# Inverse roots by steps on VectorE, masks added by TensorE, the state norm behind its input product, and the last layer tile by tile, in an eight-core two-block transformer kernel

**Trace summary.** The page is one execution under the profiler, slowest core; times in us unless marked ns, Lnnn a source line. Parts: engine busy times, 40 slices in busy tenths (PEclk is TensorE's granted clock), DMA queues, the critical chain, the costliest instruction groups (busy, mean ns, idle before and its releaser), DMA issues. The chain is left out here.

```text
span 285.4 us, 5199 instructions; the slowest of 8 cores (277.7 to 285.4 us)
## 1 busy us (share of the span) xinstructions
PE 250.3 (88%) x1738; PEld 188.5 (66%) x1748; DVE 182.0 (64%) x474; ACT 155.9 (55%) x449; POOL 168.0 (59%) x213
## 2 busy tenths in 40 slices
PE   6879899999999999999979987979579988857784
PEld 2645576776788988898647966545458765446653
DVE  2898964554965666658866756877674537944332
ACT  3755665533664454443634871647955782759321
POOL 3799843622475564877799473458876513983230
PEclk9999965555999999999997999988979999999999
DMA  5999900000000000000010000030000000030001
GB/s 129 312 343 340 319 12 2 0 2 0 3 0 3 0 2 0 0 2 1 1 28 9 2 0 2 0 75 19 21 0 2 0 2 0 0 76 2 2 0 37
DMA packets 3514, 12.50 MB, mean 44 GB/s; under 512 B 416, under 2 KB 1696, under 8 KB 2848
## 3 DMA queue, kind: packets, MB, share of 16 engines
q1 hardware_dynamic: 3344, 12.04, 13.7%
q10 hardware_dynamic: 144, 0.13, 0.1%
HBM read 10.33 MB, written 0.26 MB: 37 GB/s over the span
## 5 line engine op out<-in xcount | busy, mean ns | idle before, releaser
L695 POOL TENSOR_TENSOR low<-low,wqk 128x256 f32<-128x256 f32 (+1 forms) x48 | 35.1, 742 | 23.9 <-PE ps L1159 16.0
L865 ACT ACTIVATE low<-ps 128x256 f32<-128x256 f32 (+1 forms) x48 | 18.5, 386 | 32.4 <-POOL low L695 20.3
L613 POOL TENSOR_TENSOR rings<-rings,pack_attention 128x512 f32<-128x512 f32 x16 | 20.5, 1281 | 22.5 <-ACT rings L830 22.3
L1686 DVE SCALAR_TENSOR_TENSOR low<-low,ps 128x256 f32<-128x256 f32 (+1 forms) x48 | 20.0, 417 | 20.9 <-ACT wqk L866 20.3
L1146 PE MATMUL ps<-xt,gate_w 128*128 128x256 f32 (+1 forms) x96 | 30.2, 397 | 0.1
L724 POOL TENSOR_TENSOR qr<-rope_a,rope_b 128x512 f32<-128x512 f32 x16 | 21.0, 1319 | 15.0 <-DVE ss L1860 15.0
L1147 PE MATMUL ps<-xt,up_w 128*128 128x256 f32 (+1 forms) x96 | 29.5, 389 | 0.0
L1159 PE MATMUL ps<-down_w,low 128*128 128x128 f32 (+1 forms) x192 | 27.5, 277 | 2.1 <-POOL low L695 2.1
L1159 PEld LDWEIGHTS ps<-down_w,low 128*128 128x128 f32 (+1 forms) x192 | 26.2, 191 | 4.6 <-POOL low L695 2.2
L738 POOL TENSOR_TENSOR rings<-rings,wmax 128x512 f32<-128x512 f32 x16 | 17.0, 1062 | 18.9 <-DVE wmax L1884 18.9
L821 ACT ACTIVATE rings<-ps,maxes 128x128 f32<-128x128 f32 x64 | 19.5, 367 | 14.3 <-DVE maxes L1560 14.2
(11 more groups left out here) (254 smaller groups left out, 593.3 us busy)
## 6 DMA issues: line engine op xcount, KB each, us to landing
pack_layer<-in_layer SPq DMA_DIRECT2D x2, 1557.0 KB, 28.6
down_w<-in_down_w SPq DMA_DIRECT2D x1, 1536.0 KB, 20.8
vte<-vt SPq DMA_DIRECT2D x12, 128.0 KB, 2.4
gate_w<-in_gate_w SPq DMA_DIRECT2D x1, 1408.0 KB, 12.4
up_w<-in_up_w SPq DMA_DIRECT2D x1, 1408.0 KB, 16.2
pack_rear<-in_rear SPq DMA_DIRECT2D x1, 840.0 KB, 20.7
pack_attention<-in_attention SPq DMA_DIRECT2D x1, 690.0 KB, 7.7
qr<-in_rope SPq DMA_DIRECT2D x1, 512.0 KB, 22.0
```

The source lines that it names most:

```text
L613: G.tensor_tensor(p_cur[:, q % 2], pt[:, q % 2], key_before[:].unsqueeze(1).to_broadcast([P, 4, P]), ALU.mult).then_inc(a_cur, 1)
L695: G.tensor_tensor(hid[0:n, k % 2, :], sil[0:n, k % 2, :], up[0:n, k % 2, :], ALU.mult).then_inc(m_hid, 1)
L865: A.activation(sil[0:n, k % 2, :], ps[0:n, k % 2, 0:TH], ACT.Tanh, scale=0.5)
L1686: V.scalar_tensor_tensor(sil[0:n, k % 2, :], sil[0:n, k % 2, :], 1.0, ps[0:n, k % 2, 0:TH], ALU.add, ALU.mult).then_inc(m_silu, 1)
```

**Old kernel.**

- time, median of 3 runs: 289.86 us (289.25 to 290.71)
- the profiled execution: time, span of its slowest core: 287.23 us, 285.4 us
- TensorE matmul busy: 250.3 us (88%), 1738 instructions
- TensorE weight load busy: 188.5 us (66%)
- VectorE busy: 182.0 us (64%), 474 instructions
- ScalarE busy: 155.9 us (55%), 449 instructions
- GpSimd busy: 168.0 us (59%), 213 instructions

**Computes.**

```python
def _local_attention(q, k, v):            # 16 heads of 8, window 128
    scores = einsum('bhnqd,bhnkd->bhnqk', qb, kb) * scale
    scores = where((dist > 0) & (dist <= w) & (k_gpos >= 0), scores, NEG)
    return einsum('bhnqk,bhnkd->bhnqd', softmax(scores), vb)
...
lscores = where(lat_allowed, einsum('bhsd,bhld->bhsl', rq, rk) * lscale, NEG)   # 4 heads, 64 latents
lat_out = einsum('bhsl,bhld->bhsd', softmax(lscores), rv)
...
# state-space stage, u = layernorm(x)
Bu = einsum('btd,nd->btn', u, B_w)
h = ifft(K_hat * fft(Bu)).real            # a causal recurrence along the tokens
y = einsum('btn,dn->btd', h, C_w) + D * u
...
def _layer(x, wqkv, qs, ksc, wo, lg, lb, w1, b1, w2, b2):   # twice, 8 heads of 64, window 64
    q, k, v = split(shift_token(x) @ wqkv)
    q = l2norm(q) * qs
    k = l2norm(k) * ksc
    q, k = rotary_xpos(q, k)
    x = x + local_attention(q, k, v) @ wo
    h = layernorm(shift_token(x)) * lg + lb
    a, g = split(h @ w1 + b1)
    return x + (a * gelu(g)) @ w2 + b2
...
x = x + attn(layernorm(x)); x = x + moe(layernorm(x)); x = x + ssm(layernorm(x)); x = x + ffn(layernorm(x))
```

**Patch.**

- The inverse root of the squared norms of queries and keys: from one power on GpSimd to 11 dependent small operations on VectorE (a start from the bits, then two correction steps), twice for each part. The queries are scaled on GpSimd, the keys on VectorE as before.
- The own-block mask of the first 8 pairs and the latent mask: from VectorE to a bf16 product of the identity and the mask that starts the accumulation on TensorE. The bf16 masks and identity come packed from the host, so that no cast is made.
- The sum of the latent probabilities comes from a column of ones beside the values, in the product that makes the output.
- The mean of the state norm is taken out of the weight (once, `centre` times `bw2`), the transposes read the rows before the norm, and the inverse deviation is multiplied in after the input product.
- In the last part the work from `wo` to the store is done for one tile and then the other, in banks of their own.
- The load of ScalarE's Gelu table in parts 0 and 3 stands ahead of the use; the zero products stand at other places, and all lists of places are new.

```diff
+LAST = 3
+ROOT_STEPS = 11
 WARM_UP = 11
...
-    "root": [[83, 88], [106, 109], [114, 120], [130, 132]],
...
+    "q_scaled": [[89, 93], [107, 109], [115, 119], [131, 132]],
...
+    "root": [[166, 167, 168, 170, 172, 176, 178, 179, 180, 181, 183, 185, 188, 190, 192, 193, 194, 195, 196,
+        197, 198, 199], [229, 230, 232, 233, 234, 235, 236, 237, 238, 239, 240, 243, 244, 246, 247, 248,
+        249, 250, 251, 252, 253, 254], [262, 263, 265, 266, 267, 268, 269, 270, 274, 275, 276, 281, 283,
+        284, 285, 286, 287, 288, 290, 291, 292, 293], [320, 321, 322, 323, 324, 325, 326, 327, 328, 329,
+        330, 331, 332, 334, 335, 336, 337, 338, 339, 340, 341, 342]],
...
-ZEROS_IN_PAIR = [2, 1, 1, 2, 0, 0, 3, 2, 3, 0, 0, 0, 0, 0, 0, 1, 0, 0, 0, 0, 0, 0, 0, 2, 0, 0, 2, 0, 0, 0, 0, 0]
-ZEROS_IN_LAYER = [[0, 0, 0, 0, 1, 0, 0, 1], [0, 0, 0, 0, 0, 0, 0, 0], [0, 0, 0, 0, 3, 0, 3, 2], [3, 0, 1, 2, 0, 3, 0, 3]]
+ZEROS_IN_PAIR = [3, 1, 0, 0, 0, 2, 1, 0, 0, 0, 0, 0, 1, 1, 0, 0, 0, 0, 0, 0, 0, 0, 0, 0, 0, 0, 0, 0, 0, 0, 0, 0]
+ZEROS_BEFORE_PAIR = [0, 0, 1, 0, 0, 0, 2, 1, 0, 0, 0, 1, 1, 0, 0, 0, 1, 0, 0, 0, 0, 0, 0, 0, 0, 0, 0, 0, 0, 0, 0, 0]
+ZEROS_IN_LAYER = [[0, 0, 0, 0, 0, 2, 1, 1], [0, 1, 0, 1, 0, 0, 2, 2], [0, 1, 0, 0, 0, 1, 2, 3], [0, 1, 2, 1, 1, 1, 2, 0]]
...
-    "gelu_set": [[226], [206], [227], [225]],
...
+    "gelu_set": [[160], [228], [210], [224]],
...
-                  ("own_half", P, 2), ("lat_mask", P, NT * NLAT), ("lat_valid", P, NT), ("rout_w", 32, P),
+                  ("own_half", P, 2), ("lat_mask", P, NT * NLAT // 2), ("ident_bf", P, P // 2), ("cur_mask", P, P // 2), ("lat_valid", P, NT), ("rout_w", 32, P),
...
+        def ff_tiles(j, piece):
+
+            return (0, 2) if j < LAST else (piece, piece + 1)
...
+        def ff_bank(j, piece):
+
+            return bank(j, 3) if j < LAST else 4 + 2 * piece
...
-            def root(j, t):
-
-                pool.wait_ge(d["parts"], at(j, "parts", 2 * t + 2))
-                c = slice(16 * t, 16 * t + 16)
-                need(mark(G.tensor_scalar(inv[:, j, c], ss[:, j, c], 1e-24, None, ALU.max)))
-                G.tensor_tensor(inv[:, j, c], inv[:, j, c], minus_half[:], ALU.pow).then_inc(d["root"], 1)
+            def scaled_queries(j, t):
+
+                u = 2 * t
+                pool.wait_ge(d["root"], at(j, "root", ROOT_STEPS * (t + 1)))
+                pool.wait_ge(d["rot"], at(j, "rot", u + 1))
+                q = qr[:, u, :].rearrange("p (h k) -> p h k", h=8)
+                G.tensor_tensor(q, q, inv[:, j, 8 * u:8 * u + 8].unsqueeze(2).to_broadcast([P, 8, W]),
+                                ALU.mult).then_inc(d["q_scaled"], 1)
...
+                for _ in placed(s, ACT_AT["s_centre"]):
+
+                    act.wait_ge(b_made, 1)
+                    A.copy(bw2[:], ps[:, bank(0, 3), 0:P]).then_inc(b_centred, 1)
...
+                if qb == 0:
+                    if p == 0:
+                        wait_loaded(pe, "attention")
+                    T.matmul(both[:, :, P:2 * P], ident_bf, cur_mask.unsqueeze(1).to_broadcast([P, 2, P]),
+                             start=True, stop=False, skip_group_check=True)
                 for a in range(2):
                     u = 4 * (r // 4) + a
                     last = T.matmul(both[:, a, (0 if qb else P):2 * P], qk[slot, u, qb * P:(qb + 1) * P].bitcast(F32R),
-                                    qk[slot, u + 2, first:(qb + 1) * P].bitcast(F32R), start=True, stop=(qb == 0),
...
+            def zeros_before(p):
+
+                if ZEROS_BEFORE_PAIR[p]:
+                    if pair_done_for(p):
+                        pe.wait_ge(a_probs, pair_done_for(p))
+                    full_array_work(pair_bank(p), ZEROS_BEFORE_PAIR[p])
...
+                    for a in range(2):
+                        T.matmul(ps[:, a, :].rearrange("p (t h l) -> p t h l", t=2, h=LH), ident_bf,
+                                 lat_mask[:, 2 * a:2 * a + 2].unsqueeze(2).to_broadcast([P, 2, LH, NLAT]),
+                                 start=True, stop=False, skip_group_check=True)
                     for t in range(NT):
                         last = T.matmul(ps[:, t // 2, (t % 2) * 256:(t % 2 + 1) * 256], rqt[:, t * P:(t + 1) * P],
-                                        rk_bd[:].rearrange("p h l -> p (h l)"), start=True, stop=True)
+                                        rk_bd[:].rearrange("p h l -> p (h l)"), start=False, stop=True,
+                                        skip_group_check=True)
                     last.then_inc(l_scores, 1)
...
+                for _ in placed(s, PE_AT["s_centre"]):
+
+                    wait_loaded(pe, "rear")
+                    pe.wait_ge(centre_ready, 1)
+                    pe.wait_ge(a_out, NT)
 
                 for h in range(NH):
                     for _ in placed(s, PE_AT["s_made"][h]):
 
-                        pe.wait_ge(s_xn, h + 1)
+                        pe.wait_ge(m_added, TT * NE * (h + 1))
                         if h:
                             pe.wait_ge(x3_ready, h)
+                        else:
+                            pe.wait_ge(b_centred, 1)
                         for i in range(2):
-                            last = T.transpose(ps[:, bank(h, 3), i * P:(i + 1) * P], xn_ssm[:, 2 * h + i, :], ident[:])
+                            last = T.transpose(ps[:, bank(h, 3), i * P:(i + 1) * P], x[:, 2 * h + i, :], ident[:])
...
-                for _ in placed(s, PE_AT["wo"][j]):
-
-                    pe.wait_ge(d["ot"], at(j, "ot", WH))
-                    for i in range(2):
-                        t = 2 * h + i
+                for p in placed(s, PE_AT["wo"][j]):
+
+                    a, b = ff_tiles(j, p)
+                    pe.wait_ge(d["ot"], at(j, "ot", 2 * b))
+                    if j == LAST:
+                        pe.wait_ge(x4_ready, 1)
+                    for i in range(a, b):
                         for n in range(NP):
-                            last = T.matmul(ps[:, bank(j, 3), i * P:(i + 1) * P], ot[h][:, n, i * P:(i + 1) * P], wo[l][:, n, :],
-                                            start=(n == 0), stop=(n == NP - 1))
+                            last = T.matmul(of_wo(j, p, i), ot[h][:, n, i * P:(i + 1) * P],
+                                            wo[l][:, n, :], start=(n == 0), stop=(n == NP - 1))
                     last.then_inc(d["wo"], 1)
...
-                for _ in placed(s, PE_AT["ga"][j]):
-
-                    pe.wait_ge(d["f_cols"], j + 1)
+                for p in placed(s, PE_AT["ga"][j]):
+
+                    cols = ff_cols(j, p)
+                    pe.wait_ge(d["f_cols"], j + p + 1)
                     for c in range(3):
                         lo, n = H_CHUNKS[c]
-                        last = T.matmul(gate_part(j, c), w1[l][:, HID + lo:HID + lo + n], hn, start=True, stop=True)
-                        if c == 1:
+                        last = T.matmul(gate_part(j, p, c), w1[l][:, HID + lo:HID + lo + n], hn[:, cols],
+                                        start=True, stop=True)
+                        if c == (2 if j == LAST else 1):
                             last.then_inc(d["ga"], 1)
                     for c in (2, 0, 1):
                         lo, n = H_CHUNKS[c]
-                        last = T.matmul(value_part(j, c), w1[l][:, lo:lo + n], hn, start=True, stop=True)
+                        last = T.matmul(value_part(j, p, c), w1[l][:, lo:lo + n], hn[:, cols], start=True, stop=True)
                         if c != 0:
...
-                prev = both[:, :, 0:P] if p // 8 else never[:].unsqueeze(1).to_broadcast([P, 2, P])
                 V.copy_predicated(both[:, :, P:2 * P], take_prev[:].unsqueeze(1).to_broadcast([P, 2, P]),
-                                  prev).then_inc(a_picked, 1)
+                                  both[:, :, 0:P]).then_inc(a_picked, 1)
 
             def local_max(p):
 
-                dve.wait_ge(a_picked, p + 1)
+                if p < 8:
+                    dve.wait_ge(a_scores, p + 1)
+                else:
+                    dve.wait_ge(a_picked, p - 7)
...
                 dve.wait_ge(l_scores, 1)
-                for a in range(2):
-                    n = mark(V.tensor_tensor(lat3[:, 2 * a:2 * a + 2],
-                                             ps[:, a, :].rearrange("p (t h l) -> p t h l", t=2, h=LH),
-                                             lat_mask[:, 2 * a:2 * a + 2].unsqueeze(2).to_broadcast([P, 2, LH, NLAT]),
-                                             ALU.add))
-                need(n)
-                need(mark(V.tensor_reduce(lat_s[:, 0], lat2, AX_X, ALU.max)))
-                V.tensor_tensor(lat2, lat2, lat_s[:, 0].unsqueeze(2).to_broadcast([P, 16, NLAT]),
+                raw = ps[:, 0:2, :].rearrange("p b c -> p (b c)").rearrange("p (n l) -> p n l", l=NLAT)
+                need(mark(V.tensor_reduce(lat_s[:, 0], raw, AX_X, ALU.max)))
```

(154 more changed lines are left out.)

426 lines of the change are left out of this document (206 added, 220 removed), and 9 rows, old and new, of tables (ACT_AT, DVE_AT).

**Effect.** The time is 266.06 us (265.58 to 266.27) against a median of 289.56 us (285.64 to 290.71) of the kernel before on the same chip, 23.5 us less. The profiled execution after took 265.96 us with a span of 264.2 us on its slowest core; before, the span was 285.4 us. The difference of these spans, 21.2 us, is what the traces are read for.

The account below looks back on a forecast made before the run. No single engine was taken to bound the kernel, but a row of stages with different limits. Gains of 3 + 3 + 2 + 2 + 4 = 14 us gave 276 us, range 266 to 285.

Parts of the forecast that it names:

- Picks and latent work off VectorE give 3 us in the first attention: First attention, 20 to 40 us, VectorE nearly full: eight picks (4.9 us of VectorE) go away; 3 us counted, latent work included.
- The low clock could go either way, worth up to 10 us: TensorE at 40 to 60 us: with fewer waits it may keep the full clock longer, worth up to 10 us; outside the sum.
- A power of 3 us on GpSimd holds up the experts; taking it off gives 3 us, and the state norm 2: Where last experts meet the first layer part: powers off GpSimd, 3 us; state norm off its two halves' path, 2 us.
- 11 steps of about 0.18 us replace 3.19 us, about 1 us off the waits in two parts, 2 us in all: Layer parts: the 3.19 us power becomes 11 steps, 2.0 us; about 1 us off the waits in two exposed parts, 2 us.
- Two tiles in turn and an early table load, 4 us: The end, 16.2 us after the last window's copy: two tiles hide half the first steps, the 1.28 us load moves ahead; 4 us.
- The small operations push the experts back and the low clock lasts longer, 293 us: Strongest counter-case: VectorE's small operations take back 7 us in experts and layers, low clock costs 10 us more: 293 us; slower 0.06.

**Why the direction was right and the sum too small.**

**Main cause.** The kernel went from 289.56 to 266.06 us. Between the profiled spans of the slowest cores, 285.4 and 264.2 us, lie 21.2 us. 14.1 us of them are shorter stages behind the first attention: the experts 3.3, the state stage 1.5, the layers 4.4, the end 4.9. The other 7.1 us lie in the first attention and are TensorE's clock: before, the slowest core ran 33.6 us of it at half speed, after 9.8 us, and at equal low clock the stage took the same 91.2 us in both kernels. With the 16 zero products of the first attention left out the low clock is back (28 us) and the time is 6.4 us longer, while every stage behind stays short; with the picks put back on VectorE as well it is 6.6 us longer. With the last part in one piece it is 7.9 us longer. With the powers back on GpSimd beside the query scaling it is about 20 us longer, but VectorE's steps alone, put into the kernel before, made that one 10.8 us longer as well. So the operations and the order they stand in are one change: in the old order neither the steps nor the masks gave anything by themselves.

**"Picks and latent work off VectorE give 3 us in the first attention": nothing of it is seen.** At equal low clock the rows of half 1, with which the first attention ends, came at 91.2 us in both kernels. The masks on TensorE alone, put into the kernel before, made it 2.1% slower: the clock fell sooner, and cores with the same low clock were still 2 to 3 us later, about what the eight mask products take on TensorE (0.27 to 0.42 us each). VectorE's high share between 20 and 40 us was no proof that TensorE's end waited for it in that order. In the new order it seems to: with the picks back on VectorE the rows came 2 us later at an equal mean clock (91.3 and 91.5 against 89.2 us), in one execution. Why the clock falls sooner with the masks in the old order was not found.

**"The low clock could go either way, worth up to 10 us": this was the term that the sum left out.** It was 7.1 us. The row that held it was in sight: 40 to 60 us, TensorE 19.5 of 20 us busy at a clock of 0.50. And the spans of the cores in that trace had its price: 8.4 us of the first attention between a core with 33.6 us of low clock and one with 9.8. The slowest core sets the time, so a stretch that is long on some cores costs its full length. The Trainium skill, TensorE: Matmul & The Clock Gate, section What's actually happening, says that throttled is the default and that activity releases it. By that rule products of zeros should help, and in the kernel after they do: without them the low clock goes from 9.8 to 28 us. But the kernel before had 19 of them in this stage and the kernel after has 16, and in the kernel before TensorE was busy 38.4 us of the 40 from 35 to 75 us, at a mean clock of 0.57. Neither their number nor TensorE's busy share tells the clock by itself. That their new places or the new order keep it up is the reading that is left; the kernel before with only the new places was not tried.

**"A power of 3 us on GpSimd holds up the experts; taking it off gives 3 us, and the state norm 2": the sizes were right, the reason in part.** To the last expert 3.3 us were gained, to the state output 1.5 us. With the powers put back the experts took 8 us longer, so there they do hold them up. But with only the roots moved in the kernel before, the experts took 65.0 us instead of 63.3. The steps stand in VectorE's list ahead of the experts' sums, and beside a GpSimd addition a step takes 1.25 us, not 0.17. The state norm was put back only together with three other operations: the state stage then took 12.2 to 12.4 us instead of 9.0, and none of the other three moved it alone.

**"11 steps of about 0.18 us replace 3.19 us, about 1 us off the waits in two parts, 2 us in all": a step was sized right, a root was not, and the gain was too small.** A step took 0.17 us, one behind the other every 0.21 us, but a root took that pace, 2.3 us, only once. VectorE's other work stands between the steps, and the eight roots took 2.3 to 7.9 us from first to last step, six of them 3.4 us or more, longer than the power's 2.93. So a shorter root is not where the gain comes from. From the state output to the last rotation of queries and keys 2.3 us were gained, from there to their last transpose on TensorE 1.4 (5.3 to 3.9 us), and to the copy of the last window's result 0.7: 4.4 us. With the powers back the stage of 3.9 us took 9.8.

**"Two tiles in turn and an early table load, 4 us": right, 4.9 us.** From the last copy's start to the end 16.6 us became 11.7. In one piece, with the early table load still there, it was 18.0 us on the core least touched (mean clock 0.987), as TensorE's clock fell to half in the longer waits. So the pieces are needed, and the load alone did nothing.

**"The small operations push the experts back and the low clock lasts longer, 293 us": the first half is real, but not with this order.** It is what the roots alone did to the kernel before (299.9 us). The second half did not come: its slowest core had the clock of the kernel before in the first attention, 0.76 between 20 and 90 us.

The forecast of 276 us was 14 us of gain, and 23.5 us were measured, 0.06 us inside the lower end of the range, 266; one of the four executions, 265.58 us, lay outside it. That it fell inside was luck: of the forecast parts the first attention's 3 us did not come, the stages behind gave 14.1 us for 11, and the clock, which the sum did not hold, gave 7.1. The step at fault is the first attention's: it put 3 us on VectorE's picks and nothing on the low clock, and the runs showed it the other way round. Open: how much the new order would give with the old operations in an order of their own. The runs here can't tell, because a list made for other operations is no fair control.

**What to carry to other kernels.**

Where engines run fixed lists against each other, an operation moved to another engine has no price of its own: with the roots on GpSimd instead of VectorE one order was 20 us slower (with the query scaling on GpSimd too) and the other 11 us faster. Predict the operation together with its order, and don't read an undo in a tuned list as the price of the operation. Price a low clock from the cores of one execution that differ in it, and put it into the sum, not only into the range. In a short chain at the end, try the work in pieces: here the end took 11.7 us at the full clock in two pieces and 18.0 us or more with 3 to 7 us at half clock in one (16.6 us at the full clock in the kernel before).

**What the runs showed of the hardware.**

- VectorE's small operation beside a GpSimd addition of 128x512 lasted 1.25 us, against 0.17 us alone. The same is seen after: beside GpSimd's scaling of 1.04 us a step took 1.03 us.

```profile
233.48 1.04 POOL L780 TENSOR_TENSOR qr<-qr,inv 128x512 f32<-128x512 f32 x1 [3.50 <-DVE ss L1968]
233.52 1.03 DVE L1970 TENSOR_SCALAR nw<-ss 128x16 int32<-128x16 int32 x1
```

  The Trainium skill, SBUF — State Buffer, section Who interferes with whom, says that when a VectorE instruction runs in a mode with two ports, which `tensor_scalar` can enter, whichever of the two engines issues first gets the shared ports for its whole instruction and the other blocks. These rows agree, as both ended together; in which mode the step ran no row shows.
- A power of 128x16 on GpSimd took 2.93 to 3.62 us, the scaling of 128x512 there 1.04 us: it goes by the kind of operation more than by size.
- Of a stretch at half clock only about a third was lost: 0.35 us for each us (8.4 us for 23.8 us more of it on one core than on another), although TensorE was busy 66.85 of the 70 us.
